# Attention software pipeline: projection at a unit's begin, values at its end, additions one unit earlier, a new order on the SyncE queue

**Profiler page.** The page is one execution under the profiler, slowest core; times in us unless marked ns, Lnnn a source line. Parts: engine busy times, 40 slices in busy tenths (PEclk is TensorE's granted clock), DMA queues, the critical chain, the costliest instruction groups (busy, mean ns, idle before and its releaser), DMA issues. The chain is left out here.

```text
span 4787.9 us, 142321 instructions
## 1 busy us (share of the span) xinstructions
PE 4162.5 (87%) x60031; PEld 3554.3 (74%) x60031; DVE 2816.9 (59%) x3882; ACT 2081.3 (43%) x3553; POOL 2403.5 (50%) x2142
## 2 busy tenths in 40 slices
PE   0899999798888888888888889889898887899999
PEld 0898899577767777776777767667776776899898
DVE  1455455376666667676666767666676766333332
ACT  0233333354545445454544545444544544333333
POOL 4777773365555556565555656556565654000000
PEclk9999999899999999999999999999999999999999
DMA  5221221356555565655556465555545555200100
GB/s 188 48 54 43 58 54 20 93 129 134 128 129 137 127 133 126 141 127 134 134 126 139 124 137 129 135 133 129 139 123 134 128 127 162 106 21 21 43 21 1
DMA packets 926502, 504.44 MB, mean 105 GB/s; under 512 B 702244, under 2 KB 874804, under 8 KB 919396
## 3 DMA queue, kind: packets, MB, share of 16 engines
q1 hardware_dynamic: 908916, 469.24, 39.4%
q0 software_dynamic: 13728, 14.08, 2.0%
q10 hardware_dynamic: 3296, 13.12, 0.7%
HBM read 301.20 MB, written 194.98 MB: 104 GB/s over the span
## 5 line engine op out<-in xcount | busy, mean ns | idle before, releaser
L1025 POOL TENSOR_TENSOR m_diag<-m,minus_diag 117x468 fp32r<-117x468 f32 x1440 | 1594.2, 1114 | 1327.5 <-DVE m L979 1319.6
L923 PE MATMUL psS<-q_heads,q_bd 128*117 128x156 f32 x8640 | 1553.3, 314 | 290.6 <-DMA q_heads<-q_rows 272.7
L923 PEld LDWEIGHTS psS<-q_heads,q_bd 128*117 128x117 f32 x8640 | 1294.7, 186 | 556.3 <-issue 288.7
L979 DVE TENSOR_REDUCE m<-psS 117x12 f32<-117x468 f32 x1440 | 912.5, 639 | 823.7 <-PE psS L923 807.1
L1044 ACT ACTIVATE e_sb<-psS 117x468 f32<-117x468 f32 x1438 | 783.7, 564 | 830.1 <-PE psS L931 820.6
L931 PE MATMUL psS<-m_diag,ones_block 117*117 117x468 f32 x1438 | 714.4, 497 | 0.0
L725 ACT ACTIVATE v_sb<-psP,is_sample 117x512 f32<-117x512 f32 x810 | 498.0, 686 | 391.6 <-PE psP L704 390.2
L951 PEld LDWEIGHTS psO<-e_sb,v_sb 117*32 117x32 f32 x34432 | 413.1, 113 | 187.4 <-issue 187.2
L378 PE MATMUL dnn_ps<-dnn_xT,dnn_w_part 128*128 128x256 f32 (+1 forms) x3840 | 504.1, 293 | 51.3 <-PEq L91 51.3
L225 POOL DMA_INDIRECT dnn_x<-in_table,dnn_rows_now x325 | 450.1, 1385 | 185.2 <-issue 96.6
L378 PEld LDWEIGHTS dnn_ps<-dnn_xT,dnn_w_part 128*128 128x128 f32 (+1 forms) x3840 | 486.7, 199 | 67.9 <-issue 51.9
(11 more groups left out here) (68 smaller groups left out, 3336.4 us busy)
## 6 DMA issues: line engine op xcount, KB each, us to landing
q_heads<-q_rows SPq DMA_DIRECT2D x1080, 78.0 KB
o_rows<-o_back SPq DMA_DIRECT2D x266, 312.0 KB
q_rows<-qr SPq DMA_DIRECT2D x540, 117.0 KB
q_bd<-q_rows SPq DMA_DIRECT2D x810, 78.0 KB
o_dense<-o_rows SPq DMA_DIRECT2D x532, 117.0 KB, 2.4
xt<-x_rows SPq DMA_DIRECT2D x180, 117.0 KB
att_rows<-x_out SPq DMA_DIRECT2D x172, 117.0 KB
x_rows<-dnn_x SPq DMA_DIRECT2D x16, 1248.0 KB, 4.4
```

The source lines that it names most:

```text
L923: last = nc.tensor.matmul(psS[0:T, b % RING, j * HC:(j + 1) * HC], q_bd[u % Q_RING][:, hf, g].rearrange("p s f -> p (s f)"), q_heads[u % Q ...
L979: nc.vector.tensor_reduce(m[:, b % RING, :], psS[0:T, b % RING, 0:HALF * HC].rearrange("p (h f) -> p h f", h=HEADS), AX_X, ALU.max).then_i ...
L1025: nc.gpsimd.tensor_tensor(m_diag[:, b % RING], m[:, b % RING, :].unsqueeze(2).to_broadcast([T, HEADS, F]), minus_diag[0:T, :].unsqueeze(1) ...
```

**Old kernel.**

| | kernel before |
|---|---|
| time, median of 3 | 4782.35 us |
| the profiled execution's own time | 4789.66 us |
| its span | 4787.9 us |
| TensorE matmul busy (PE) | 4162.5 us, 87% |
| weight load (PEld) | 3554.3 us, 74% |
| VectorE (DVE) | 2816.9 us, 59% |
| ScalarE (ACT) | 2081.3 us, 43% |
| GpSimd (POOL) | 2403.5 us, 50% |
| mean granted TensorE clock | 0.959 |

**Computes.**

```python
def _interact(x, wq, wv, wr):            # x: samples x 39 features x 64
    q = einsum('bfe,oe->bfo', x, wq).reshape(b, f, 8, 8)
    v = einsum('bfe,oe->bfo', x, wv).reshape(b, f, 8, 8)
    scores = einsum('bihd,bjhd->bhij', q, q) / 8 ** 0.5
    attn = softmax(scores, axis=-1)
    out = einsum('bhij,bjhd->bihd', attn, v).reshape(b, f, 64)
    return relu(out + einsum('bfe,oe->bfo', x, wr))
for i in range(3):
    att = _interact(att, wq[i], wv[i], wr[i])
```

**Modification.** Inside a unit the projection of unit u+2 and the values of unit u+1 change places: the projection moves to the unit's first bank, the values to its end. The input turn is made for unit u+3 instead of u+2, so the stage's begin turns three inputs instead of two. `LAG` goes from 4 to 3: the addition of a unit comes one unit earlier, and its result is used by the projection of the next unit. VectorE's transpose of the normed mixes back comes one bank later. On SyncE an iteration now writes the mixes of unit u-2, writes the queries of unit u+2, reads the mixes of unit u-2, stores and loads, and reads the queries of unit u+2. The mixes' ring in DRAM goes from three to two.

```diff
-    LAG = STREAMS - 2
+    LAG = STREAMS - 3
-    o_dram = nc.dram_tensor("o_rows", (3, P, HALVES, HF), F32, kind="Internal").ap()
+    o_dram = nc.dram_tensor("o_rows", (2, P, HALVES, HF), F32, kind="Internal").ap()
...
-        values_at = lambda u: PARTS * u // HALF // 2 * 2
+        project_at = lambda u: PARTS * u // HALF // 2 * 2
         turn_at = lambda u: (PARTS * u + 6) // HALF // 2 * 2
-        project_at = lambda u: (PARTS * u + 10) // HALF // 2 * 2
+        values_at = lambda u: (PARTS * u + 10) // HALF // 2 * 2
...
             def _(sp):
                 for u in range(units):
-                    if 0 <= u - 3 < added:
-                        if u > LAG - 1:
-                            sp.wait_ge(res_added, u - 3)
-                        sp.wait_ge(o_out, O_OUT * (u - 2))
-                        read_o(sp, (u - 3) % 3)
+                    if 0 <= u - 2 < added:
+                        sp.wait_ge(turned_back, u - 1)
+                        write_o(sp, u % 2)
+                    if u + 2 < units:
+                        sp.wait_ge(qr_copied, 2 * (u + 1))
+                        write_q(sp, stream(u + 2), (u + 2) % Q_RING)
+                    if 0 <= u - 2 < added:
+                        if u > 2:
+                            sp.wait_ge(res_added, u - 2)
+                        sp.wait_ge(o_out, O_OUT * (u - 1))
+                        read_o(sp, u % 2)
                     if u >= LAG and is_out(u - LAG):
                         sp.wait_ge(out_ready, outs(u - LAG))
                         store_out(...)
-                    if u + 2 < units and first(u + 2) and step(u + 2) + 1 < STEPS:
-                        sp.wait_ge(x_turned, turned(u + 2))
-                        load_xt(sp, stream(u + 2), ...)
-                    if u + 2 < units:
-                        sp.wait_ge(qr_copied, 2 * (u + 1))
-                        write_q(sp, stream(u + 2), (u + 2) % Q_RING)
-                    if 0 <= u - 1 < added:
-                        sp.wait_ge(turned_back, u)
-                        if u > 1:
-                            sp.wait_ge(o_out, O_OUT * (u - 1))
-                        write_o(sp, (u - 1) % 3)
+                    if u + 3 < units and first(u + 3) and step(u + 3) + 1 < STEPS:
+                        sp.wait_ge(x_turned, turned(u + 3))
+                        load_xt(sp, stream(u + 3), ...)
                     if u + 2 < units:
                         sp.wait_ge(q_out, Q_OUT * (u + 1))
                         read_q(sp, (u + 2) % Q_RING, u % 2)
...
             def _(pe):
+                    u = at(b, project_at)
+                    if u is not None and u + 2 < units:
+                        if u:
+                            pe.wait_ge(x_ready, u)
+                            pe.wait_ge(v_spread, PACK * u)
+                        pe_project(pe, (u + 2) % X_RING, layer(u + 2))
+                    u = at(b, turn_at)
+                    if u is not None and u + 3 < units and first(u + 3):
+                        pe.wait_ge(qr_copied, 2 * (u + 1))
...
+                        pe_turn(pe, stream(u + 3))
                     u = at(b, values_at)
                     if u is not None and u + 1 < units:
-                        if u:
-                            pe.wait_ge(qr_copied, 2 * u)
+                        if u + 2 < units:
+                            pe.wait_ge(qr_copied, 2 * (u + 1))
+                        if u + 3 < units and first(u + 3):
+                            pe.wait_ge(x_ready, u + 1)
                         pe_values(pe, (u + 1) % X_RING, layer(u + 1))
-                    u = at(b, turn_at)
-                    if u is not None and u + 2 < units and first(u + 2):
-                        pe.wait_ge(v_spread, PACK * (u + 1))
...
-                        pe_turn(pe, stream(u + 2))
-                    u = at(b, project_at)
-                    if u is not None and u + 2 < units:
-                        pe.wait_ge(x_ready, u + 1)
-                        pe.wait_ge(v_spread, PACK * (u + 1))
-                        pe_project(pe, (u + 2) % X_RING, layer(u + 2))
...
             def _(dve):
-                    u = at(b - 2, mixed_at)
+                    u = at(b - 3, mixed_at)
...
                         dve_turn_back(dve)
...
-                            dve_relu(dve, x[(u + 2) % X_RING], x_ready)
+                            dve_relu(dve, x[u % X_RING], x_ready)
```

More of the change, by code:

```diff
@@ L764, in _ @@
             def _(sp):
-                for s in range(2):
+                for s in range(3):
                     load_xt(sp, s, s * CHUNK)
@@ L775, in _ @@
                                  q_heads[0][0:32, 0].rearrange("p hf x -> p (hf x)")).then_inc(zeros_stored, 16)
-                for s in range(2, STREAMS):
+                for s in range(3, STREAMS):
                     load_xt(sp, s, s * CHUNK)
@@ L785, in _ @@
                     read_q(sp, k, k)
-                sp.wait_ge(x_turned, 2)
-                for s in range(2):
+                sp.wait_ge(x_turned, 3)
+                for s in range(3):
                     load_xt(sp, s, STEP + s * CHUNK)
@@ L791, in _ @@
                 for s in range(STREAMS):
-                    sp.wait_ge(xt_in[s], XT * (2 if s < 2 else 1))
+                    sp.wait_ge(xt_in[s], XT * (2 if s < 3 else 1))
             @block.gpsimd
@@ L825, in _ @@
                 pe_values(pe, 0, 0)
+                pe.wait_ge(xt_in[2], XT)
+                pe.wait_ge(v_spread, PACK)
+                pe_turn(pe, 2)
             @block.scalar
@@ L838, in _ @@
                     spread(act, 0, k)
+                act.wait_ge(x_turned, 3)
+                act_take(act, 2)
         clear(sems)
@@ L874, in mixes_due @@
             return mixes[b % PARTS // 2] + b // PARTS * HALF * PARTS
-        turned = lambda u: sum(first(k) for k in range(2, u + 1))
+        turned = lambda u: sum(first(k) for k in range(3, u + 1))
         outs = lambda u: sum(is_out(k) for k in range(u + 1))
-        loads = lambda u: step(u) - (1 if stream(u) < 2 else 0)
+        loads = lambda u: step(u) - (1 if stream(u) < 3 else 0)
         with nc.Block() as block:
@@ L892, in _ @@
                         store_out(sp, step(u - LAG) * STEP + stream(u - LAG) * CHUNK + BEHIND)
-                    if u + 2 < units and first(u + 2) and step(u + 2) + 1 < STEPS:
-                        sp.wait_ge(x_turned, turned(u + 2))
-                        load_xt(sp, stream(u + 2), (step(u + 2) + 1) * STEP + stream(u + 2) * CHUNK)
-                    if u + 2 < units:
-                        sp.wait_ge(qr_copied, 2 * (u + 1))
-                        write_q(sp, stream(u + 2), (u + 2) % Q_RING)
-                    if 0 <= u - 1 < added:
-                        sp.wait_ge(turned_back, u)
-                        if u > 1:
-                            sp.wait_ge(o_out, O_OUT * (u - 1))
-                        write_o(sp, (u - 1) % 3)
+                    if u + 3 < units and first(u + 3) and step(u + 3) + 1 < STEPS:
+                        sp.wait_ge(x_turned, turned(u + 3))
+                        load_xt(sp, stream(u + 3), (step(u + 3) + 1) * STEP + stream(u + 3) * CHUNK)
                     if u + 2 < units:
@@ L955, in _ @@
                         last.then_inc(mix_done, 1)
+                    u = at(b, project_at)
[7 more added lines that the diff above has]
+                        pe.wait_ge(qr_copied, 2 * (u + 1))
+                        if loads(u + 3) > 0:
+                            pe.wait_ge(xt_in[stream(u + 3)], XT * loads(u + 3))
+                        pe_turn(pe, stream(u + 3))
                     u = at(b, values_at)
                     if u is not None and u + 1 < units:
-                        if u:
-                            pe.wait_ge(qr_copied, 2 * u)
+                        if u + 2 < units:
+                            pe.wait_ge(qr_copied, 2 * (u + 1))
+                        if u + 3 < units and first(u + 3):
+                            pe.wait_ge(x_ready, u + 1)
                         pe_values(pe, (u + 1) % X_RING, layer(u + 1))
-                    u = at(b, turn_at)
-                    if u is not None and u + 2 < units and first(u + 2):
-                        pe.wait_ge(v_spread, PACK * (u + 1))
-                        if loads(u + 2) > 0:
-                            pe.wait_ge(xt_in[stream(u + 2)], XT * loads(u + 2))
-                        pe_turn(pe, stream(u + 2))
-                    u = at(b, project_at)
-                    if u is not None and u + 2 < units:
-                        pe.wait_ge(x_ready, u + 1)
-                        pe.wait_ge(v_spread, PACK * (u + 1))
-                        pe_project(pe, (u + 2) % X_RING, layer(u + 2))
             @block.vector
@@ L1046, in _ @@
                           .then_inc(exp_done, 1)
+                    u = at(b - 1, project_at)
+                    if u is not None and u + 2 < units:
+                        act.wait_ge(qr_done, 2 * (u + 1))
```

(7 more changed lines are left out.)

**Outcome.** Faster: a run takes 4.7% less time than it did.

The kernel after takes 4552.99 us (median of four runs, 4551.97 to 4559.25) beside 4782.7 us for the kernel before: a ratio of 0.9525, 95% interval 0.9509 to 0.9542. It is faster by 230 us, where 382 us had been forecast. The profiled execution took 4551.97 us, with a span of 4549.8 us.

The account below looks back on a forecast made before the run. The prediction took TensorE to set the attention stage's pace, held up by waits for queries and the relu's x. Waits of 355 us, with low-clock stretches 460 us, less 80 us given back: 4782 less 380 is 4400 us, range 4290 to 4560.

Parts of the forecast that it names:

- the queries' wait: TensorE's scores in the attention stage wait for queries to return from DRAM, 272.7 us in all; predicted to go.
- the projections' wait for the relu's x: TensorE's projections wait for the relu's x, 82.2 us of 103.9 us; predicted to go, x coming a unit earlier.
- both waits, 355 us: TensorE's waits for queries from DRAM and for the relu's x, predicted to go: 355 us over 270 units.
- stretches at TensorE's low clock: Score matmuls slowed after waits, 1.88 us for six instead of 1.08; with both waits up to 1.7 us a unit.
- The unit's floor of 9.9 us: TensorE's need for one attention unit at full clock: 5.33 banks 7.6 us, values 1.03, projection 1.06, turns some 0.2.
- SyncE read the queries no longer behind a wait for the same unit's mixes: On SyncE's queue, query reads no longer follow that wait; queries have most of two units to travel.
- The give-back: VectorE's bursts, at 80% of a unit, hold up maxima and shifts: 0.3 us a unit, 80 us kept back.
- The way to a slower time: Mixes return late from DRAM, VectorE stands in its addition every unit: 0.5 us a unit above before, 4920 us.

**Why the prediction was right in direction and too large.**

**The main cause.** The kernel became faster because the projection, exchanged with the values, stands at the unit's begin: the queries of unit u+2 leave for DRAM at the start of unit u instead of past its middle, and scores wait for them 108.4 us instead of 272.7 us. With these positions alone put back, and everything else of the change kept, the kernel took 0.9869 of the time before instead of 0.9525, so 3.4 of the 4.75 points gained (percent of the time before) hang on them.

**SyncE's order alone.** It isn't enough: writing the mixes behind the query reads in the kernel before gave 0.9955 of its time, with the queries' wait unchanged at 275.7 us, because the reads then stood at the landing of a query write that still came late. The place of the query write on SyncE matters too, at least with late positions: moving it behind the mixes' read, directly ahead of the query reads, made the difference between 0.9869 and 1.0709 of the time before. SyncE then stood 442.6 us for the mixes' write to land and 577.3 us for the query write, one after the other, in 2700 us; with the query write ahead of the mixes' read these were 106.5 and 118.7 us, beside 437.5 us in which the query write waited for the late queries. The Trainium skill bears on this in "DMA: Bandwidth & Descriptors", section "Rules for kernel authors": to overlap a DMA with compute, issue it early and wait for its semaphore late. These two ratios agree. How the early projection does in SyncE's old order wasn't run.

**Additions a unit ahead.** The prediction had the projections' wait for the relu's x go. It did: idle time before the projections fell from 103.9 to 2.5 us, and no projection waited for the relu in any of the runs with the additions a unit ahead, not even where the projection stood late. What this is worth by itself wasn't tried; it and the order on SyncE together make up the 1.3 points that stayed with the positions put back. That it needs the new order is argued, not shown: in the old one the mixes' read for such an addition stands behind query reads that wait for a transpose which VectorE makes at about the same bank, so VectorE would stop in its addition.

**The terms that were mis-sized.** The prediction added up both waits, 355 us, and about 105 us for stretches at TensorE's low clock, 460 us in all. The x wait went, but the queries' wait went only by 164 us, and TensorE's busy time fell by 54.7 us. The unit's floor of 9.9 us was right: 12 units of a step run at 10.0 to 10.7 us. But the prediction took the unit as uniform. In six units of 18 SyncE also issues a store and a load, an iteration of it takes 12.6 us, of which 1.06 us is a wait, and TensorE is held to 12.2 us a unit. There the scores still wait for queries, about 1.2 us a unit (before: 2.0 us; in the other units 0.6 us before and nearly nothing after). The prediction also had SyncE read the queries no longer behind a wait for the same unit's mixes; but waits for an older unit's mixes took its place. From 1000 to 3700 us SyncE stood 494.0 us for VectorE's transposes of the mixes before; after, it stood 198.5 us for them and 285.2 us for the mixes' write to land, both ahead of the query reads. Only the units without stores have time for that.

The clock falls behind the long waits that are left. After a wait of 3.08 us six score matmuls took 1.91 us, against 1.08 us elsewhere:

```profile
2102.50 0.79 PE L926 MATMUL psS<-q_heads,q_bd 128*117 128x156 f32 x4 [3.08 <-DMA q_heads<-q_rows]
...
2105.68 1.91 PE L926 MATMUL psS<-q_heads,q_bd 128*117 128x156 f32 x6
```

Over five steps the mean granted clock in the six units with stores was 0.93 to 0.94 before and 0.91 to 0.95 after, while in nine units without them it was 0.98 to 1.00 before and 1.00 after. So most of the low clock was in the six units, and it stayed there. Without stores and later loads the kernel took 0.912 of the time before, which at 4782 us is 4361 us, below the forecast of 4400 us: the forecast had the size of a kernel without them.

**Queue or engines.** Are the six units held by SyncE's issuing or by the DMA engines that carry the transfers? About half is the issuing: from ScalarE's queue the same stores and loads gave back 2.0 of the 4.05 points that they cost, and the queries' wait fell to 35.3 us. The rest stayed, and VectorE's wait for the mixes rose from 17.0 to 112.7 us. The Trainium skill, in the same section of the same page, holds that spreading transfers over issuing engines saves only the sequencer's issue time, as all run on the same 16 DMA engines. The run agrees with that as far as it goes. That the transfers account for all of the rest isn't shown, since ScalarE's own time for issuing wasn't separated. They account for some: SyncE waited 431.2 us for the mixes' write to land with the stores on ScalarE's queue and 292.2 us without stores, in the same 2700 us.

**The give-back.** The prediction kept back 80 us for VectorE's bursts (addition, relu, transposes), which it expected to hold up maxima and shifts. The new waits are 61.9 us before the shifts and 21.5 us more before the values, 83.4 us in all, so the sum was right, in part by luck. The shifts wait for GpSimd's diagonals; in one unit looked at, the shift at 2407.63 us waited 0.74 us, and its maxima had stood behind a transpose and an addition of VectorE (0.83 and 1.26 us). The values' part is another cause: they now stand behind the input turn and wait for ScalarE to take it (21.6 us).

**The way to a slower time** was that the mixes, with one unit for their way, hold VectorE in its addition. VectorE waited 17.0 us for them after, in a window of 2700 us, so it didn't come about; it did with the late projection (190.9 us), where the query write held up SyncE ahead of the mixes' read.

**What to carry to other kernels.**

Where a result goes through DRAM between two stages, produce it as early in the round as its inputs allow, and then look at what stands ahead of it on the issuing queue: a queue that waits in order passes lateness on. With the late positions put back, 437.5 us of standing at the query write made the queries late, and the mixes behind them too. Compare the round of the busiest queue (issuing and landings that it waits for) with the compute's floor, and do so for each kind of round: a mean over 18 units hid that six of them had no slack. Exchange an order only with the landings in mind: here the same two landings cost SyncE 1020 us one after the other, and 225 us where they overlapped, beside 437.5 us for the late queries.

**What the runs showed of the hardware.**

Stores and later loads are few bytes in many packets. The whole execution moved 928564 packets and 505.22 MB after, and 714225 packets and 464.93 MB without them: they are 23% of the packets and 8% of the bytes. A store's row is 39 numbers, 156 bytes. Two windows of the kernel after, with stores and without (length, busy us of TensorE, its weight loads, VectorE, ScalarE and GpSimd with their counts, granted clock, busy share of the DMA engines, GB/s), and the packets in each:

```profile
2030.00:2100.00 70.00, 60.77 (x1079) 49.25 (x1079) 45.62 (x67) 36.71 (x66) 36.83 (x38) 0.98 0.77 146
2105.00:2195.00 90.00, 87.48 (x1635) 71.38 (x1636) 71.24 (x102) 50.25 (x93) 58.80 (x56) 0.98 0.54 137
```

```profile
DMA packets 29363, 10.25 MB, mean 146 GB/s; under 512 B 25406, under 2 KB 28674, under 8 KB 29352
...
DMA packets 22317, 12.29 MB, mean 137 GB/s; under 512 B 15532, under 2 KB 21148, under 8 KB 22300
```

The rate is 146 and 137 GB/s, but 29363 packets in 70 us are 419 a microsecond against 248, most of them under 512 bytes, and the engines' busy share is 0.77 against 0.54. Whether longer rows would bring the rest of the time back wasn't tried.

Issuing also got slower in the units with stores, but not simply because the DMA engines were busier. As means over 11 steps, the four query reads that SyncE issues in a row took 2.87 us in the units with stores and 2.43 us in the others; with the late positions alone put back it was 2.74 and 2.37 us. But with the stores on ScalarE's queue it was 2.38 and 2.39 us, though the DMA engines were no less busy in the units with stores (0.77 to 0.80 over five steps, beside 0.73 to 0.76 after). So it was seen only where SyncE itself issued the store and the load directly ahead of the query reads. In the kernel before, where two writes stand between, it was 2.13 and 2.42 us. What holds the issuing there stays open.
